# Numerator masks from TensorE to GpSimd, values two steps behind, in a two-attention and experts kernel

### What is the reference?

```python
# first attention: the denominator runs over all keys, the numerator alone is causal
attn_num = jnp.exp(jnp.einsum('bhqd,bhkd->bhqk', q_rot, k_rot) / scale)
attn_den = jnp.exp(jnp.einsum('bhqd,bhkd->bhqk', q, k) / scale)
attn_den = jnp.sum(attn_den, axis=-1, keepdims=True)
attn = attn_num / attn_den
causal = jnp.tril(jnp.ones((c, c), jnp.float32))[None, None]
attn = jnp.where(causal == 0, 0.0, attn)
y = jnp.einsum('bhqk,bhkd->bhqd', attn, v)
...
# second attention
scores = jnp.where(causal, scores, -jnp.inf)
attn = jax.nn.softmax(scores, axis=-1)
```

### What does the change do?

Numerators are no longer masked in PSUM. Behind the exponential of a diagonal step's last slot, GpSimd sets the entries of `prob` whose key is behind the query's place to zero, for four heads at once. `prob` has three buffers instead of two, and `pv` comes two steps behind `num` instead of one. GpSimd's cosine product moves from the `proj` item to the `sine` item. The bias of the residual is added in two halves, three steps behind the item that loads it. The scratch for dynamic DMA descriptors is set to 8,192. The maxima keep their mask product.

```diff
+PROBS = 3
...
-             (13, ("residual", q)), (16, ("op", 0, 0, q)), (18, ("op", 0, 1, q)),
+             (13, ("residual", q)), (16, ("bias", 0, q)), (16, ("bias", 1, q)), (17, ("op", 0, 0, q)), (18, ("op", 0, 1, q)),
...
-        if s >= 1:
-            own.append(("pv", a, s - 1, q))
-        if s >= 2 and closes(s - 2):
-            own.append(("ot", a, (s - 2) // NSTEP, STEPS[(s - 2) % NSTEP][0], q))
+        if s >= 2:
+            own.append(("pv", a, s - 2, q))
+        if s >= 3 and closes(s - 3):
+            own.append(("ot", a, (s - 3) // NSTEP, STEPS[(s - 3) % NSTEP][0], q))
...
+def diagonal(s):
+    half, kb, lo, w = STEPS[s % NSTEP]
+    return lo == kb * P
...
-        prob = sb("prob", [P, 2, GROUP * HALF])
+        prob = sb("prob", [P, PROBS, GROUP * HALF])
...
-                                    head(turned, g % 2, 0, j, rows_)[:, lo:lo + w], start=True, stop=not diagonal)
-                                if diagonal:
-                                    last = nc.tensor.matmul(dst[:, 0:P], idb[:], mask_sb[:, 0, :],
-                                                            start=False, stop=True)
+                                    head(turned, g % 2, 0, j, rows_)[:, lo:lo + w], start=True, stop=True)
...
+                            if diagonal(s):
+                                pe.wait_ge(masked, plan.masked[("num", a, s, SCORE_SLOTS[i] - 1, q)] + 1)
...
-                            if part == 0 and n >= 2:
-                                act.wait_ge(pv_done, n - 1)
+                            if part == 0 and n >= PROBS:
+                                act.wait_ge(pv_done, n - PROBS + 1)
...
-                        if kind == "residual":
-                            pool.wait_ge(residual_landed, 16 * (plan.residual[item] + 1))
-                            nc.gpsimd.tensor_tensor(xs_of(q)[:, :, :], xs_of(q)[:, :, :], bout_sb[:].unsqueeze(1).to_broadcast([P, TT, D]),
+                        if kind == "bias":
+                            pool.wait_ge(residual_landed, 16 * (plan.residual[("residual", q)] + 1))
+                            half = xs_of(q)[:, 4 * item[1]:4 * item[1] + 4, :]
+                            nc.gpsimd.tensor_tensor(half, half, bout_sb[:].unsqueeze(1).to_broadcast([P, TT // 2, D]),
                                                     ALU.add).then_inc(bias_added, 1)
-                        elif kind == "proj":
-                            n = plan.unit[item]
-                            wait_drained(pool, item)
+                        elif item in plan.masked:
+                            a, s = item[1:3]
+                            for k in range(SCORE_SLOTS[s % NSTEP]):
+                                wait_drained(pool, ("num", a, s, k, q))
+                            n = plan.pv[("pv", a, s, q)]
+                            block_ = prob[:, n % PROBS, :].rearrange("p (h n) -> p h n", h=GROUP)[:, :, 0:P]
+                            nc.gpsimd.affine_select(block_, block_, [[0, GROUP], [1, P]], ALU.is_ge, 0.0, base=0,
+                                                    channel_multiplier=-1).then_inc(masked, 1)
+                        elif kind == "sine":
+                            n = plan.unit[("proj", *item[1:])]
+                            wait_drained(pool, ("proj", *item[1:]))
...
-    nc = bacc.Bacc("TRN2", target_bir_lowering=False, num_devices=1)
+    nc = bacc.Bacc("TRN2", target_bir_lowering=False, num_devices=1, dynamic_dma_scratch_size=8192)
```

More of the change, by code:

```diff
@@ L173, in attention @@
         items += spread(own, now)
-    items += [("pv", a, NALL - 1, q), ("ot", a, GROUPS - 1, 1, q)]
+    items += [("pv", a, NALL - 2, q), ("pv", a, NALL - 1, q), ("ot", a, GROUPS - 1, 1, q)]
     return items + [x for _, x in beside]
@@ L264, in __init__ @@
         self.slot = number(lambda x: x[0] in self.USE_SLOT)
+        self.masked = number(lambda x: x[0] == "num" and diagonal(x[2]) and x[3] == SCORE_SLOTS[x[2] % NSTEP] - 1)
         self.bank = number(lambda x: x[0] in ("ot", "mx"))
@@ L345, in build_sequences @@
         idb = sb("idb", [P, P], BF16)
-        mask_sb = sb("mask_sb", [P, 2, P], BF16)
+        mask_sb = sb("mask_sb", [P, P], BF16)
         table_sb = sb("table_sb", [P, 2, T])
@@ L400, in build_sequences @@
         pv_done = sem("pv_done")
+        masked = sem("masked")
         o_drained = sem("o_drained")
@@ L562, in _ @@
                             prior = plan.last_before(lambda k: k[0] == "pv" and k[2] // NSTEP % 2 == par
-                                                     and k[2] % NSTEP == NSTEP - 2, item)
+                                                     and k[2] % NSTEP == NSTEP - 3, item)
                             if prior:
@@ L751, in _ @@
                             heads = GROUP // SCORE_SLOTS[i]
-                            diagonal = lo == kb * P
                             rows_ = STACK + PARTS * a
@@ L798, in _ @@
                                 last = nc.tensor.matmul(slot[:, k * HALF + w - P:k * HALF + w], idb[:],
-                                                        mask_sb[:, 1, :], start=False, stop=True)
+                                                        mask_sb[:], start=False, stop=True)
                             give(item, last)
@@ L815, in _ @@
                                     vs_of(a, q)[:, kb, GROUP * g + j, :],
-                                    prob[:, plan.pv[item] % 2, j * HALF:j * HALF + w],
+                                    prob[:, plan.pv[item] % PROBS, j * HALF:j * HALF + w],
                                     start=kb == 0, stop=closes(s), tile_position=(0, 32 * j))
@@ L867, in _ @@
                             n = plan.pv[("pv", item[1], s, q)]
-                            if part == 0 and n >= 2:
-                                act.wait_ge(pv_done, n - 1)
+                            if part == 0 and n >= PROBS:
+                                act.wait_ge(pv_done, n - PROBS + 1)
                             slot = filled(act, item)
-                            dst = prob[:, n % 2, heads * part * HALF:heads * (part + 1) * HALF]
+                            dst = prob[:, n % PROBS, heads * part * HALF:heads * (part + 1) * HALF]
                             nc.scalar.activation(dst.rearrange("p (h n) -> p h n", h=heads)[:, :, 0:w],
@@ L1084, in _ @@
                             h = item[2]
-                            if item[1] == 0 and h == 0:
-                                dve.wait_ge(bias_added, plan.residual[("residual", q)] + 1)
+                            if item[1] == 0:
+                                dve.wait_ge(bias_added, 2 * plan.residual[("residual", q)] + h + 1)
                             dst = (zs_of if item[1] == 1 else xs_of)(q)
@@ L1525 @@
     at = np.arange(P)
-    keys_first = np.where(at[:, None] > at[None, :], MASKED, 0.0)
-    mask = np.stack([keys_first, keys_first.T], 1)
+    mask = np.where(at[:, None] < at[None, :], MASKED, 0.0)
     before = np.stack([at[:, None] < at[None, :], np.ones((P, P), bool)], 1).astype(f32)
```

### Where does the old version spend its time?

The page is one execution under the profiler, slowest core; times in us unless marked ns, Lnnn a source line. Parts: engine busy times, 40 slices in busy tenths (PEclk is TensorE's granted clock), DMA queues, the critical chain, the costliest instruction groups (busy, mean ns, idle before and its releaser), DMA issues. The chain is left out here.

```text
span 4338.4 us, 56901 instructions
## 1 busy us (share of the span) xinstructions
PE 3648.8 (84%) x21744; PEld 1812.5 (42%) x21744; DVE 2135.0 (49%) x3744; ACT 2435.6 (56%) x3791; POOL 365.2 (8%) x218
## 2 busy tenths in 40 slices
PE   3877888888888878887888888888888778599999
PEld 2223333333343334333433333333333333388888
DVE  4431567356644575357536653556255756432121
ACT  1888853885377636874587448754785233222322
POOL 1000000010000000000000000000000000023332
PEclk8999999999899989999999999999999888789999
DMA  5435322732253325432541244324532122221111
GB/s 115 97 80 101 70 53 58 142 60 59 51 124 69 71 60 108 79 71 60 105 88 44 58 104 93 69 50 87 114 71 53 23 52 50 90 66 53 53 56 40
DMA packets 185181, 319.75 MB, mean 74 GB/s; under 512 B 28142, under 2 KB 62191, under 8 KB 183792
## 3 DMA queue, kind: packets, MB, share of 16 engines
q1 hardware_dynamic: 175952, 289.35, 30.8%
q0 software_dynamic: 8960, 26.75, 2.0%
HBM read 214.43 MB, written 102.37 MB: 73 GB/s over the span
## 5 line engine op out<-in xcount | busy, mean ns | idle before, releaser
L873 ACT ACTIVATE prob<-slot 128x1024 f32<-128x1024 f32 (+2 forms) x1280 | 1190.2, 939 | 1184.5 <-PE slot L773 657.4
L884 ACT ACTIVATE slot<-slot 128x1024 f32<-128x1024 f32 x1024 | 1045.9, 1022 | 80.3 <-PE slot L781 80.1
L769 PE MATMUL slot<-turned 99*128 99x512 bf16 (+6 forms) x3072 | 829.4, 344 | 236.9 <-DVE maxes L1125 60.9
L1125 DVE TENSOR_REDUCE maxes<-slot 128x1 f32<-128x768 f32 (+7 forms) x768 | 707.9, 954 | 339.8 <-PE slot L798 336.5
L781 PE MATMUL slot<-plain 96*128 96x512 bf16 x2048 | 620.4, 394 | 126.2 <-ACT slot L884 69.6
L813 PE MATMUL o_bank<-prob,vs 128*17 128x512 f32 (+3 forms) x6144 | 687.1, 522 | 10.2 <-DVE o_sb L1147 5.3
L769 PEld LDWEIGHTS slot<-turned 96*128 96x128 bf16 (+1 forms) x3072 | 281.2, 101 | 691.2 <-issue 168.3
L795 PE MATMUL slot<-turned 96*128 96x512 bf16 (+3 forms) x1536 | 411.7, 347 | 151.5 <-DVE maxes L1125 79.2
L773 PE MATMUL slot<-mask_sb,idb 128*128 128x128 bf16 x2048 | 403.7, 225 | 0.0
L915 POOL TENSOR_TENSOR tmp<-tmp,table_sb 128x1024 f32<-128x1024 f32 x64 | 159.2, 2488 | 2438.5 <-ACT tmp L856 1378.8
L781 PEld LDWEIGHTS slot<-plain 96*128 96x128 bf16 x2048 | 149.0, 99 | 449.4 <-ACT slot L884 187.6
(11 more groups left out here) (155 smaller groups left out, 3363.8 us busy)
## 6 DMA issues: line engine op xcount, KB each, us to landing
head_parts<-parts SPq DMA_DIRECT2D x288, 256.0 KB
turned<-head_parts SPq DMA_DIRECT2D x448, 128.0 KB, 8.3
plain<-head_parts SPq DMA_DIRECT2D x224, 128.0 KB, 7.0
turned<-head_parts SPq DMA_DIRECT2D x64, 384.0 KB, 6.1
turned<-head_parts SPq DMA_DIRECT2D x64, 256.0 KB, 6.6
plain<-head_parts SPq DMA_DIRECT2D x32, 384.0 KB, 4.5
xs<-in_x SPq DMA_DIRECT2D x9, 1024.0 KB, 17.8
plain<-head_parts SPq DMA_DIRECT2D x32, 256.0 KB, 5.3
```

What stands on the lines that cost most here:

```text
L769: last = nc.tensor.matmul(dst, head(turned, g % 2, 1, j, rows_)[:, kb * P:(kb + 1) * P], head(turned, g % 2, 0, j, rows_)[:, lo:lo + w], s ...
L873: nc.scalar.activation(dst.rearrange("p (h n) -> p h n", h=heads)[:, :, 0:w], slot[:].rearrange("p (h n) -> p h n", h=heads)[:, :, 0:w], A ...
L884: nc.scalar.activation(slot[:], slot[:], ACT.Exp, scale=SCALE, accum_out=sums[:, qb, h:h + 1]).then_inc(drained(item), 1)
L1125: nc.vector.reduce_max(maxes[:].rearrange("p (j t) -> p j t", t=TT)[:, j:j + heads, qb], slot[:].rearrange("p (h n) -> p h n", h=heads)[:, ...
```

### How long did it take before?

| | us |
|---|---|
| median of three runs | 4,341.38 |
| the profiled execution | 4,340.19 |
| its span in the trace | 4,338.4 |
| TensorE busy (84% of the span) | 3,648.8 |
| ScalarE busy (56%) | 2,435.6 |
| VectorE busy (49%) | 2,135.0 |
| GpSimd busy (8%) | 365.2 |
| mean granted TensorE clock | 0.937 |

### Faster or slower?

The kernel now needs 1.1% less time.

The changed kernel took 4,288.44 us (median of four runs, 4,279.07 to 4,301.87) against 4,336.36 us of the kernel before (four runs): a ratio of 0.9891, with a 95% interval of 0.9857 to 0.9926. It is about 48 us faster, where 66 us were forecast (from the 4,341 us known then to 4,275), and inside the range. The profiled execution took 4,283.22 us, with a span of 4,281.5 us and a mean granted TensorE clock of 0.935.

The account below looks back on a forecast made before the run. No engine was taken as full, TensorE nearest, filling a ring of three slots that ScalarE or VectorE drains. From 4,341 us, 76 us for masks less 10 us for the cosine product gave 4,275 us, between 4,205 and 4,345 us.

Parts of the forecast that it names:

- The mask products' gain: Both attentions: 2048 mask products leave TensorE's stream, 121 us over eight sequences, of which 76 us were counted as gain.
- the share on the path: Of TensorE's freed time, 4.3 us counted in a first attention and 5.2 us in a second: 9.5 us per sequence.
- The evidence: First attention: ScalarE waits 44.5 us of 270 for numerators, 19.6 of them with a mask product as last one waited for.
- The bias was said to lie off the path: Residual's bias on GpSimd: adding it in halves lies off the path; no gain was counted for it.
- The values two steps behind were booked as cover for the masks alone: Values in the attentions: two steps behind, at 3.6 to 5.6 us a step, they hide GpSimd's masks; no gain counted.
- GpSimd's masks are hidden, as said: Attentions: 512 masks on GpSimd, estimated at 0.6 to 1.2 us each, are hidden by the later values.
- The 10 us taken off for the cosine product: GpSimd's cosine product starts later, at the sine item and behind masks; VectorE sometimes waits for it, 10 us off the gain.
- The rival, GpSimd standing in order and holding others up: GpSimd stands at a mask or cosine product, VectorE's rotary addition waits 2 us in 64 units: 4,390 us; slower 0.16.
- The experts' part did not change: Experts' part of the kernel: it should not change.

### Why the gain came, and why it was smaller than forecast

The change made the kernel faster by 1.1% (ratio 0.9891, 0.9857 to 0.9926), and not by what it does to the masks. About half comes from the residual's bias, added by GpSimd in two halves and three steps behind its load (24 us), and about half from multiplying by the values two steps behind the scores (19 us); the mask's move to GpSimd, which was to bring everything, brought nothing. That the time lay inside the forecast's range is luck: two terms that the forecast held at nothing gave 43 us, in the place of a term of 76 us that was nil.

- **The mask products' gain, forecast as 76 us, was nil.** This is the step that failed. Their price in TensorE's stream was right (0.059 us from one start to the next at the median, 0.072 us on average, 121 to 148 us in all), but the share on the path was put at 9.5 of 15.1 us for each sequence. With the products put back on TensorE, and all else of the change kept, the kernel took 4,285.2 us; with no numerator mask anywhere 4,285.5 us; as changed 4,288.4 us. What was freed went two ways: TensorE waited 70 us longer, most of it for slots that ScalarE and VectorE had not yet drained, and it spent 103 us more at 1.2 GHz, worth up to 51 us. Only past that slack does a product cost time: a second one beside each took the kernel from a ratio of 0.9892 to 0.9972. All this was measured with the bias and the later values in place; taking the products out of the kernel before, with its values one step behind, was not run.
- **The evidence was misread.** That a mask product is the last thing ScalarE waited for says which instruction ended the wait, not that the wait ends sooner without it. ScalarE waited 44.5 us for numerators in a first attention before and 40.7 us after. Over the whole execution it is plainer still. With the masks on TensorE and all else changed, 656.3 of ScalarE's 1,127.0 us ended at a mask product; with no numerator masks it waited 1,104.7 us (the number behind the second bar):

```profile
L880 ACT ACTIVATE prob<-slot 128x1024 f32<-128x1024 f32 (+2 forms) x1280 | 1189.0, 939 | 1127.0 <-PE slot L780 656.3
```

```profile
L877 ACT ACTIVATE prob<-slot 128x1024 f32<-128x1024 f32 (+2 forms) x1280 | 1186.3, 939 | 1104.7 <-PE slot L776 1103.2
```

- **The bias was said to lie off the path. It was worth about 24 us.** With the bias alone moved, the kernel before gave a ratio of 0.9944. VectorE had waited 48 us in six places for GpSimd's addition of 4.5 us, which itself had waited for the load, and with it the slot stayed full and TensorE stood up to 4.24 us. The forecast weighed the waits at the values and at GpSimd's cosine product, not those at the output addition that reads the bias. TensorE's own waits at that addition were only 15 us; a somewhat higher clock (0.943 where it was 0.937 in the profiled executions) goes with the rest, and which is cause and which effect is not shown. The edit also put the first half of the output projection one step later, and what that did by itself is open.
- **The values two steps behind were booked as cover for the masks alone.** Together with the third buffer, the smaller descriptor scratch that makes room for it and the wait of a group's loads that goes with it, and on top of the bias, they took the ratio from 0.9944 to 0.9900, about 19 us, with the masks still on TensorE. The intervals overlap, but every run was faster than every run with the bias alone. Why the gain comes is open: VectorE's wait for the maxima's scores fell from 335.9 to 274.7 us, but its wait for the finished values grew from 187.1 to 295.1 us, and its idle time as a whole went only from 2,168 to 2,161 us.
- **GpSimd's masks are hidden, as said.** Each takes 0.73 us (0.6 to 1.2 us were estimated), and values waited 4.4 us for them in the whole run. VectorE's busy time rose from 2,135.0 to 2,169.6 us, and the kernel without masks, with VectorE busy for 2,137.0 us, took the same time.
- **The 10 us taken off for the cosine product are not borne out.** VectorE did wait 10.0 us for it, but in the kernel without masks it did not wait there at all, and that kernel was no more than 3 us faster, within the noise.
- **The rival, GpSimd standing in order and holding others up, is real, though at another item.** Its 4,390 us is reached only if the masks' gain is kept, not given back: 4,341 us and 128 us (2 us in each of 64 units) less 76 us is 4,393 us. With the bias put back to one addition at its load, the changed kernel took 4,370.2 us (ratio 1.0093). GpSimd stood up to 18.1 us for the load with masks behind it, and TensorE waited 74.9 us for masks. So adding the bias three steps behind its load gives 24 us in the kernel before, and in the changed kernel, where masks stand behind it, it saves 82 us.
- **The experts' part did not change**, as said: from the last score product to the end of the span 609 us before and 608 us after.

The mean granted clock of the profiled executions goes with TensorE's idle time (the span less its busy time). It was 0.951 at 612 us idle (each mask product twice), 0.943 to 0.945 at 676 to 679 us (the bias alone; with the later values; the masks back on TensorE), 0.937 at 690 us (the kernel before), 0.933 to 0.935 at 745 to 746 us (no masks; the changed kernel) and 0.926 at 816 us (the bias put back). That idle time is what holds the clock down is not shown: with 2,000 products of 17 columns added to the changed kernel TensorE was idle 639 us, and the clock stayed at 0.930 to 0.933.

The masks' price on VectorE is seen in one cast from SBUF to SBUF, 689 ns on average before, 687 ns in the kernel without masks, and in the changed kernel:

```profile
L1037 DVE CAST parts<-rest 128x1024 bf16<-128x1024 f32 x96 | 77.7, 810 | 1.4
```

The Trainium skill, "SBUF — State Buffer", section "Who interferes with whom", says that a VectorE cast in its two-port mode and a GpSimd instruction exclude each other, and that on trn2 a `tensor_reduce` never contends. The trace agrees: this cast grew by 121 ns on average, and the maxima's reductions stayed at 954 ns.

### What carries over to other kernels?

When several engines hand round a few buffers, price an instruction by its start-to-start distance and then ask how much the producer waits already: 121 us taken from an engine that waits 532 us gave nothing here. Look up every wait at the lines that a diff touches, the small ones too: one half of the gain stood in a row of 44 us. On an engine that works in order, whatever waits for a load belongs as late as its reader allows, the more so once others depend on that engine: it was worth 24 us here without masks on GpSimd, and 82 us with them. And a forecast that comes out in its range says little of its terms; only runs with one part at a time told these apart.

### What did the runs show of the hardware?

- Going from a full-array product (128 by 128) to two 17-column products at tile positions and back cost TensorE about 0.25 us for each round, the two products included, and its profile shows it as "issue" before the weight load. The Trainium skill, "TensorEngine Tiling (Array Packing)", section "Key Properties", says that a change of tiling mode drains TensorE. The trace agrees with it.
- In kernels otherwise alike, the mean granted clock was 0.929 to 0.933 with no mask products for the numerators, 0.945 to 0.947 with 2,048, and 0.948 to 0.953 with 4,096. Other things move it as much: it was 0.935 to 0.944 in the kernel before, which has the 2,048 too, and 0.922 to 0.928 in the kernel whose masks stood behind a load. So work taken from TensorE can come back as a lower clock, as 103 us more at 1.2 GHz did here.
- On GpSimd a select over 128 x 512 f32 took 0.63 us at best and 0.73 us on average, a two-input product over 1,024 elements 2.44 us.
